# Gathered rows placed in PSUM first, turned one-hots made by comparing, and the power taken for four groups at once

### Which function is being tuned?

```python
hi = h[ei]
hj = h[ej]
x = jnp.concatenate((hi, hj, d2), axis=-1)
msg = jax.nn.silu(x @ mW1 + mb1)
msg = _layer_norm(msg, ln_g, ln_b)
msg = jax.nn.silu(msg @ mW2 + mb2)
agg = jax.ops.segment_sum(msg, ei, num_segments=h.shape[0])
```

### Which lines change?

In `messages` the turned one-hots are no longer made by TensorE transposes and a copy by ScalarE. The first stage writes three words of every slot to DRAM (`tile_words`); SyncE reads them back, spread over 126 partitions, for two groups at a time, and VectorE compares them with each partition's number. ScalarE copies the gathered rows into the PSUM bank, TensorE accumulates onto it, and ScalarE's silu reads PSUM; the addition by VectorE is gone. The power and the shift are computed for four groups at once, as are the row numbers of the gathers. `ps_agg` has two banks. The ring has 12 places for 8, and the pipeline is three steps deeper. The four-word `slots` in SBUF becomes two words.

```diff
-RING = 8
+RING = 12
+RUN = 4
+CHUNK = 2
+CHUNKS = -(-GROUPS // CHUNK)
+HELD = 3
+LANDINGS = 6
...
+            "tile_words": nc.dram_tensor("tile_words", (WORDS - 1, TILES, P), F32).ap(),
...
-                sp.wait_ge(by_tile_in[b], 16)
+                n = min(P, TILES - b * P)
+                sp.wait_ge(words_odd if b % 2 else words_even, b // 2 + 1)
+                sp.dma_start(dram["tile_words"][:, b * P:b * P + n, :].rearrange("w t p -> t w p"),
+                             words_by_tile[0:n, b]).then_inc(kept["words_out"][min(b, 1)], 16)
...
+                nc.vector.tensor_copy(words_by_tile[0:n, b],
+                                      by_tile[0:n, b, :].rearrange("t (p w) -> t w p", w=WORDS)[:, 1:, :]
+                                      ).then_inc(words_even, 1)
...
-        tile_bin = sb("tile_bin", [1, TABLE_P * TABLE_C], I32)
+        tile_bin = node_rows[BIN:BIN + 1].rearrange("p b f -> p (b f)")[:, 0:TABLE_P * TABLE_C].bitcast(I32)
         dst_row = sb("dst_row", [P, RING, 2], I32)
-        onehot = sb("onehot", [P, RING, 2, P])
-        onehot_t = sb("onehot_t", [P, 2, 2, P], F32R)
+        onehot = sb("onehot", [P, 4, 2, BIN])
+        onehot_t = sb("onehot_t", [P, HELD, CHUNK * 2 * P], F32R)
         rows = [sb(f"rows{r}", [P, 2, D]) for r in range(RING)]
         st6 = sb("st6_m", [P, 2, 6])
         mv = sb("mv_m", [P, RING, 2, 2])
         rstd = sb("rstd_m", [P, RING, 2])
+        moved = sb("moved", [P, RUN, 2])
         shift = sb("shift", [P, RING, 2])
-        half = sb("half_m", [P, 2])
-        one = sb("one_m", [P, 1])
+        half = sb("half_m", [P, RUN, 2])
         t_hi = sb("t_hi", [P, 2, 2, KC, P], F32R)
         t_lo = sb("t_lo", [P, 2, 2, KC, P], F32R)
 
         def psum(name, n=2, width=512):
             return [ctx.enter_context(nc.psum_tensor(f"{name}{k}", [P, width], F32)) for k in range(n)]
 
-        ps_oh = ctx.enter_context(nc.psum_tensor("ps_oh", [P, 512], F32))
         ps_pre = psum("ps_pre")
         ps_rt = psum("ps_rt")
         ps_z = psum("ps_z")
-        ps_agg = ctx.enter_context(nc.psum_tensor("ps_agg", [P, 512], F32))
+        ps_agg = psum("ps_agg")
...
+        def run_of(j, r, d):
+
+            return RING // RUN * j + (r - d) // RUN, (r - d) % RING
+
         @block.sync
         def _(sp):
-            sp.dma_start(tile_bin[:], one_row(dram["tile_bins"])).then_inc(table_in, 16)
+            sp.dma_start(tile_bin, one_row(dram["tile_bins"])).then_inc(table_in, 16)
+            sp.wait_ge(kept["words_out"][0], 16)
+            for c in range(CHUNKS):
+                first = 2 * CHUNK * c
+                last = min(first + 2 * CHUNK, TILES)
+                if first < P <= last:
+                    sp.wait_ge(kept["words_out"][1], 16 * (-(-TILES // P) - 1))
+                if c >= HELD:
+
+                    sp.wait_ge(a_gathered, CHUNK * (c - HELD + 1))
+                size = (last - first) * P
+                words = dram["tile_words"][:, first:last, :].rearrange("w t p -> w (t p)")
+                sp.dma_start(onehot_t[0:BIN, c % HELD, 0:size].bitcast(F32), words[0:1, :].broadcast_to([BIN, size])
+                             ).then_inc(words_in[c % HELD], 16)
+                sp.dma_start(onehot_t[BIN:P, c % HELD, 0:size].bitcast(F32), words[1:3, :]
+                             ).then_inc(words_in[c % HELD], 16)
             sp.wait_ge(table_in, 16)
 
         @block.gpsimd
@@ -1030,107 +1080,113 @@
                     if live(RING):
 
                         hold(pool, part_ready, n - RING + 1)
-                    hold(pool, dst_ready, n + 1)
+                    if isinstance(n, int) and n == 2:
+
+                        pool.wait_ge(kept["words_out"][0], 16)
+                        pool.wait_ge(kept["words_out"][1], 16 * (-(-TILES // P) - 1))
+                    if r % RUN == 0:
+                        hold(pool, dst_ready, run_of(j, r, 0)[0] + 1)
                     for i in range(2):
                         nc.gpsimd.indirect_dma_start(
                             rows[r][:, i, :], None, dram["b_rows"],
-                            bass.IndirectOffsetOnAxis(ap=dst_row[:, r, i:i + 1], axis=0)).then_inc(b_landed[r], 16)
-                if live(2):
-
-                    g, q = n - 2, (r - 2) % RING
-                    hold(pool, stats_ready, g + 1)
-                    nc.gpsimd.tensor_scalar(mv[:, q, :, 1], mv[:, q, :, 1], 1.0, LN_EPS, ALU.mult,
+                            bass.IndirectOffsetOnAxis(ap=dst_row[:, r, i:i + 1], axis=0)).then_inc(b_landed[r % LANDINGS], 16)
+                if live(5) and (r - 5) % RUN == 0:
+
+                    m, s = run_of(j, r, 5)
+                    ready = RUN * (m + 1)
+                    hold(pool, stats_ready, min(ready, GROUPS) if isinstance(ready, int) else ready)
+                    nc.gpsimd.tensor_scalar(mv[:, s:s + RUN, :, 1], mv[:, s:s + RUN, :, 1], 1.0, LN_EPS, ALU.mult,
                                             ALU.add).then_inc(eps_added, 1)
-                    pool.wait_ge(eps_added, g + 1)
-                    nc.gpsimd.tensor_tensor(rstd[:, q, :], mv[:, q, :, 1], half[:], ALU.pow).then_inc(rstd_ready, 1)
-
-            pipeline(pool, step, 2)
+                    pool.wait_ge(eps_added, m + 1)
+                    nc.gpsimd.tensor_tensor(rstd[:, s:s + RUN, :], mv[:, s:s + RUN, :, 1], half[:], ALU.pow
+                                            ).then_inc(rstd_ready, 1)
+
+            pipeline(pool, step, RUN)
 
         @block.scalar
         def _(act):
-            def place_rows(n, r):
-
-
-                nc.scalar.activation(dst_row[:, r, :], slots[:, ds(2 * n, 2), 0], ACT.Copy
+            def place_rows(g, r, size):
+
+
+                nc.scalar.activation(dst_row[:, r:r + size, :],
+                                     slots[:, ds(2 * g, 2 * size), 0].rearrange("p (g i) -> p g i", i=2), ACT.Copy
                                      ).then_inc(dst_ready, 1)
 
-            place_rows(0, 0)
+            place_rows(0, 0, RUN)
+            act.wait_ge(bits_set, 2)
 
             def step(j, r, live):
                 n = RING * j + r
-                if live(-1):
-                    place_rows(n + 1, (r + 1) % RING)
-                if live(4):
-
-                    g, q = n - 4, (r - 4) % RING
-                    act.wait_ge(shift_ready, g + 1)
+                if r % RUN == 0:
+                    size = min(RUN, GROUPS - n - RUN) if isinstance(n, int) else RUN
+                    if size > 0:
+                        place_rows(n + RUN, (r + RUN) % RING, size)
+                if live(1):
+                    g, q = n - 1, (r - 1) % RING
+                    act.wait_ge(b_landed[q % LANDINGS], 32 * (RING // LANDINGS * j + (r - 1) // LANDINGS + 1))
+                    nc.scalar.activation(ps_pre[q % 2][:], rows[q][:].rearrange("p i f -> p (i f)"), ACT.Copy
+                                         ).then_inc(seeded, 1)
+                if live(7):
+
+                    g, q = n - 7, (r - 7) % RING
+                    if (r - 7) % RUN == 0:
+                        act.wait_ge(shift_ready, run_of(j, r, 7)[0] + 1)
                     for i in range(2):
                         nm = nc.scalar.activation(rows[q][:, i, :], rows[q][:, i, :], ACT.Identity,
                                                   bias=shift[:, q, i:i + 1], scale=rstd[:, q, i:i + 1])
                     nm.then_inc(norm_ready, 1)
-                if live(6):
-                    g, k = n - 6, (r - 6) % 2
+                if live(9):
+                    g, k = n - 9, (r - 9) % 2
                     act.wait_ge(z_ready, g + 1)
-                    nc.scalar.activation(rows[(r - 6) % RING][:], ps_z[k][:].rearrange("p (i n) -> p i n", i=2), ACT.Silu
+                    nc.scalar.activation(rows[(r - 9) % RING][:], ps_z[k][:].rearrange("p (i n) -> p i n", i=2), ACT.Silu
                                          ).then_inc(msg_ready, 1)
-                if live(0):
-                    k = r % 2
-                    act.wait_ge(onehot_turned, n + 1)
-                    if live(2):
-
-                        act.wait_ge(a_gathered, n - 1)
-                    nc.scalar.activation(onehot_t[:, k], ps_oh[:, 0:2 * P].rearrange("p (i n) -> p i n", i=2),
-                                         ACT.Copy).then_inc(onehot_t_ready, 1)
-                if live(4):
-                    g, k = n - 4, (r - 4) % 2
+                if live(7):
+                    g, k = n - 7, (r - 7) % 2
                     act.wait_ge(rows_turned, g + 1)
-                    if live(4 + 2):
+                    if live(7 + 2):
 
                         act.wait_ge(z_ready, g - 1)
                     nc.scalar.activation(t_hi[:, k].rearrange("p i c e -> p (i c e)"), ps_rt[k][:], ACT.Copy
                                          ).then_inc(hi_ready, 1)
                 if live(1):
-                    g, x = n - 1, rows[(r - 1) % RING]
-                    act.wait_ge(pre_ready, g + 1)
```

(180 more changed lines are left out.)

29 lines of the change are left out of this document (16 added, 13 removed).

### Where does the old version spend its time?

One profiled execution on the slowest core, in us unless ns is written; L12 is line 12 of the kernel. 1 busy time (PEld: TensorE's weight loads), 2 busy tenths in 40 slices (PEclk: granted clock), 3 DMA queues, 4 the chain that ended last, 5 costly groups with the idle time before them and its releaser, 6 DMA issues. The chain is left out here.

```text
span 2660.1 us, 63199 instructions
## 1 busy us (share of the span) xinstructions
PE 2021.8 (76%) x14160; PEld 1862.6 (70%) x14161; DVE 2100.5 (79%) x6765; ACT 1692.5 (64%) x3817; POOL 1766.6 (66%) x2247
## 2 busy tenths in 40 slices
PE   0000595008999999999999999999999969819990
PEld 0000484007999999999999999999999857719980
DVE  9995474028999999999999999999999837746766
ACT  5440121027888888888888888888888835518870
POOL 0007777737887878878878878788788714765660
PEclk9999998558999999999999999999999989959995
DMA  5000243012222222222222222222222354534548
GB/s 162 0 0 9 72 145 95 6 37 73 73 73 72 71 71 73 73 71 71 73 71 73 72 70 73 71 73 72 70 74 72 69 166 123 149 113 140 159 141 296
DMA packets 139315, 230.56 MB, mean 87 GB/s; under 512 B 33241, under 2 KB 88991, under 8 KB 138964
## 3 DMA queue, kind: packets, MB, share of 16 engines
q0 software_dynamic: 60672, 139.93, 18.1%
q1 hardware_dynamic: 69508, 81.69, 10.1%
q10 hardware_dynamic: 9040, 7.85, 0.9%
HBM read 167.41 MB, written 61.73 MB: 86 GB/s over the span
## 5 line engine op out<-in xcount | busy, mean ns | idle before, releaser
L1035 POOL DMA_INDIRECT rows<-b_rows,dst_row x838 | 841.5, 1004 | 229.8 <-issue 146.8
L1162 PE MATMUL ps_z<-w_hi,t_hi 128*128 128x256 f32 x1676 | 547.2, 326 | 0.0
L1149 PE MATMUL ps_agg<-rows,onehot 128*126 128x256 f32 x1676 | 454.4, 394 | 18.8 <-DVE node_rows L1184 16.3
L1163 PE MATMUL ps_z<-w_lo,t_hi 128*128 128x256 f32 x1676 | 468.0, 279 | 0.0
L1164 PE MATMUL ps_z<-w_hi,t_lo 128*128 128x256 f32 x1676 | 467.7, 279 | 0.0
L1068 ACT ACTIVATE rows<-rows,shift,rstd_m 128x256 f32<-128x256 f32 x838 | 452.5, 587 | 0.0
L1184 DVE TENSOR_TENSOR node_rows<-node_rows,ps_agg 126x256 f32 x838 | 345.3, 412 | 105.4 <-issue 88.7
L460 POOL DMA_INDIRECT sorted_edges<-pay,place x245 | 240.9, 983 | 279.7 <-DVE place L802 199.5
L1095 ACT ACTIVATE rows<-rows 128x512 f32<-128x512 f32 x419 | 265.0, 632 | 188.3 <-DVE rows L1240 182.9
L1149 PEld LDWEIGHTS ps_agg<-rows,onehot 128*126 128x126 f32 x1676 | 281.2, 187 | 74.2 <-DVE node_rows L1184 23.8
L1045 POOL TENSOR_TENSOR rstd_m<-mv_m,half_m 128x2 f32<-128x2 f32 x419 | 306.8, 732 | 35.0
(11 more groups left out here) (316 smaller groups left out, 4359.4 us busy)
## 6 DMA issues: line engine op xcount, KB each, us to landing
x_e<-by_expert SPq DMA_DIRECT2D x56, 260.0 KB, 3.0
rows<-b_rows,dst_row POOLq DMA_INDIRECT x838
y_back<-y_rows SPq DMA_DIRECT2D x49, 252.0 KB
b_rows<-b_out SPq DMA_DIRECT2D x50, 126.0 KB
u_rows<-u_out SPq DMA_DIRECT2D x50, 126.0 KB
xh_rows<-xh_out SPq DMA_DIRECT2D x50, 126.0 KB
u_row_up<-u_rows SPq DMA_DIRECT2D x50, 126.0 KB
xh_row_up<-xh_rows SPq DMA_DIRECT2D x50, 126.0 KB
```

What stands on the lines that cost most here:

```text
L1035: nc.gpsimd.indirect_dma_start(rows[r][:, i, :], None, dram["b_rows"], bass.IndirectOffsetOnAxis(ap=dst_row[:, r, i:i + 1], axis=0)).then_ ...
L1149: mm = pe.matmul(ps_agg[0:BIN, i * D:(i + 1) * D], onehot[:, q, i, 0:BIN], rows[q][:, i, :], start=True, stop=True)
L1162: pe.matmul(z, t_hi[:, k, i, c, :], w2_hi[:, c, :], start=(c == 0), stop=False)
L1163: pe.matmul(z, t_hi[:, k, i, c, :], w2_lo[:, c, :], start=False, stop=False)
```

### How long did it take before?

| | |
|---|---|
| median of 3 runs | 2664.86 us (2664.08 to 2666.12) |
| span of the profiled execution | 2660.1 us |
| PE busy | 2021.8 us (76%) |
| DVE busy | 2100.5 us (79%) |
| ACT busy | 1692.5 us (64%) |
| POOL busy | 1766.6 us (66%) |
| stretch 1500 to 2100 us, inside `messages` | PE 588.72, DVE 556.94, ACT 510.52, POOL 483.14 us busy |
| first and last adding of sums | 622.6 and 2148.7 us |
| DMA in that stretch | 25% of the 16 engines, 72 GB/s |

### Did it help?

Slower: a run takes 10.7% more time than it did.

The kernel after takes 2948.08 us (median of 4, 2943.43 to 2952.05), against 2664.57 us for the kernel before in the same session: 1.1065 times as long, with a 95% interval of 1.1049 to 1.1082. The forecast was 2547 us. Times are those of executions in the fast state, or of a single execution where the text says so; one execution of the last experiment took 9362.67 us, over three times the others, and is left out without an explanation.

The account below looks back on a forecast made before the run. The prediction took VectorE to pace the kernel before and TensorE, with ScalarE right behind, the kernel after. Its terms: 2665 - 126 (loop) + 8 (filling and DRAM round trip) = 2547 us, 8 times in 10 between 2490 and 2600.

Parts of the forecast that it names:

- So the bound moves to TensorE: Message loop: TensorE, left at 3.2 us a step without two transposes, becomes the limit, with ScalarE right behind at 3.15.
- VectorE paced the kernel before: Message loop before: VectorE, busy 3.38 us of a 3.64 us step, plus register loads between its additions, sets the pace.
- The busy times: Message loop after, per step: VectorE below 3.05 us, ScalarE 3.15, TensorE 3.2.
- The strongest way to slower: Message loop: 54 MB more DMA makes gathers late for ScalarE's copy; steps about 3.7 us, 2700 us total; slower 0.05.
- The gain that was expected: Message loop: 3.34 us a step, 0.30 less than before, or 126 us over 419 steps.
- The filling: Three more steps of pipeline filling and the words' round trip through DRAM: some 8 us added.

Follow-up runs that it names:

- the last experiment: VectorE's straight one-hot comparison moved ahead of its two register loads and first addition of sums, against the kernel with the power one step later: 2752.14 us.

### Why was the prediction wrong?

**The main cause.** The message loop runs in a cycle that goes through GpSimd's queue: ScalarE copies gathered rows into PSUM, takes the silu, VectorE takes the statistics, GpSimd takes the power of four groups, and the next gather stands behind that power in the same queue. The power stands behind the gather of the group only two later than the newest one it needs, as in the kernel before, but the change made the way around longer. A round took 13.44 us over three groups and an ordinary step of 3.43 us was the fourth, 4.22 us a group, where the kernel before took 3.64. With the power issued one step later, and nothing else changed but the number of landing semaphores, the kernel took 2720.29 instead of 2948.08 us, and ScalarE's wait for gathered rows fell from 303.6 to 6.1 us.

**The step that failed: "So the bound moves to TensorE".** That VectorE paced the kernel before was right: in 600 us of its trace VectorE waited 2.7 us for anything but its own queue. From there the prediction added up the busy time of each engine and took the largest sum as the step. It followed no value around from one gather to the next. In the trace of the kernel before the cycle can be measured: an addition of gathered rows at 1500.03 us, the gather that its statistics release issued at 1507.58, the rows of that gather added at 1510.96. Three steps of 3.64 us are 10.9 us, and the cycle needed an estimated 10.05 of them, so less than 1 us could be added to it for free. The change added 2.54 us between rows and silu, because ScalarE's copy stands at the head of its step and the silu at the end, behind two normalizations, the second silu and a copy, and 0.9 us in the power. That comes to 13.49 us for the 13.44 measured. The copy in place of the addition was counted at 0.60 us of ScalarE's time; where it stands in the step was not counted. No run put the silu earlier. With the power taken for one group at a time the kernel was no faster, at 2954.86 us: the batching alone is not at fault.

**The busy times were right for two engines of three.** With the power one step later, VectorE is busy 450.77/159.5 = 2.83 us a step (forecast below 3.05) and ScalarE 498.82/159.5 = 3.13 (forecast 3.15); the comparison takes 0.45 us for two groups, the copy into PSUM 0.61. TensorE is busy 564.93/159.5 = 3.54 us by ends that are modelled, where 3.2 was forecast and the kernel before had 3.57; what it needs when nothing holds it up, no run shows.

**The strongest way to slower named the right wait and the wrong cause.** It said that the gathers would land late for ScalarE's copy, because the spread words add some 54 MB of transfers, at 2700 us. The gathers did land late, but they were issued late. With the words spread to one partition, 37.33 MB moved for 55.08 in the same 600 us, the time was 2938.56 us and the landing still took 2.8 us.

**The gain that was expected did not come even without the cycle: the register loads were left out of VectorE's sum.** The forecast was 3.34 us a step; with the power moved by one or by two steps it was 3.75, and 2720.29 and 2723.12 us are 2% above the kernel before. The prediction named VectorE's register loads for the kernel before and left them out for the kernel after, where it put VectorE below 3.05 us. In the trace with the power one step later VectorE's 2.83 us of work are followed by 0.90 us in which it stands idle for two register loads, which take 1.35 us together and ended after TensorE's sum was ready in all 159 steps of 600 us; in the kernel before 0.21 us a step was idle there. The idle time grew by 0.69 us, about what the removed addition had taken (0.66), and the bound never left VectorE. This is read from the trace and not shown by a run without the loads. A run that moved the one-hot's comparison ahead of them was 1.2% slower.

**The filling** was put at 8 us; the loop's first addition of sums came 15.3 us later, and the part behind the loop took 3.8 us more, whose cause is open.

**The clock is not the main cause.** TensorE's granted clock fell from 1.00 (2.4 GHz) to 0.94 on average in the loop, where TensorE stood idle for up to 2.7 us once in four groups. With the power three steps later it was 0.99, with one power a group 0.99 too (1500 to 2100 us), and both kernels took as long as the one at 0.94.

### What carries over to other kernels?

In a software pipeline over several engines, add up the cycles as well as the engines: for every queue that both feeds the pipeline and takes results from it, measure in the trace how long it takes from one input to the input that it releases, and divide by the number of groups between them. A batch of small work in a feeding queue may wait only for results that are old enough, and in a ring it may not stand behind work that needs the newest free place: here the power of four groups had two good places, and the neighbours on either side cost 230 us more. When every engine is less busy after a change, as here, look for a cycle first. And count what an engine's queue does between its instructions, register loads above all, as part of its step: removing the work that covers them may gain nothing.

### What did the runs show of the hardware?

GpSimd's power on 128x8 took 1.67 us against 0.73 on 128x2: four at once cost 2.3 times one, so batching saved 1.25 us in four groups and lengthened each wait for it by 0.94. A register load in VectorE's queue took 0.31 us, a pair with its arithmetic and checks 1.35 us, and it left VectorE idle for up to 1.48 us ahead of the addition behind it. The profile's waits put part of that idle time down to TensorE, whose sum was ready by then. A comparison of 0.41 us placed ahead of the pair shortened the idle time there by 0.17 us, and 0.14 us appeared ahead of the next addition. One more term that the prediction did not have: each gather held GpSimd for 0.95 us, and 0.30 us of idle time followed it in which nothing was waited for.
